# ScalarE's table sets loaded by hand in a mixer, attention and experts kernel

## The diff under test

The kernel now names the table set to load itself, and the compiler places no load. In the mixer the set that holds both exp and ln is loaded behind the silu of the convolution and serves the softplus and the next round's three exps; the silu set is loaded ahead of the silu of z and serves both silus. That is two loads per round in place of four. One set is loaded at the start, one ahead of attention's first exp, and one ahead of the experts' first gelu.

```diff
+LOG_EXP_SET, SILU_SET, EXP_SET, GELU_SET = (
+    "natural_log_exp_and_others", "silu_and_others", "exp_and_others", "gelu_and_others")
@@ mixer
         @block.scalar
         def _(act):
+            act.preload_act_table_set(LOG_EXP_SET)
             act.wait_ge(s_xT_in[0], 16)
...
             def silu_z(b):
+                act.preload_act_table_set(SILU_SET)
                 act.wait_ge(s_z, b.count(1, 1))
...
                 act.activation(sx[:, b.par, :, :], conv[:, :, :], ACT.Silu).then_inc(s_sx, 1)
+                act.preload_act_table_set(LOG_EXP_SET)
@@ attention
+
+            act.preload_act_table_set(EXP_SET)
 
             def exps(u):
@@ experts
+            act.preload_act_table_set(GELU_SET)
             x_high(Item(0, 0, X))
             run_steps(act, n_tiles, [(x_high_next, 0), (gelu, 0), (h_high, 0)], spare=3, per=X, peel=8)
```

## What the kernel has to compute

```python
def mixer(x):                                   # block 1
    z, xc, Bm, Cm, dtm = split(x @ in_proj_w.T)
    dt = softplus(Bm + dt_bias)                 # exp and ln
    xc = silu(causal_conv(xc, conv_w, conv_b))  # silu, 4 taps
    a_bar = exp(dt * -exp(A_log))               # exp
    y = scan(h = a_bar * h + B x; y = C h) + xh * D_param
    y = y * silu(z)                             # silu
    return rms_norm(y, norm_w) @ out_proj_w.T

x = layernorm(x + mixer(x))
x = layernorm(x + attention(x, ctx))            # block 2: exp in the softmax
x = layernorm(x + experts(x))                   # block 3: gelu, top 2 of 8
```

## Where the time went without the edit

| | before |
|---|---|
| median of 3 runs | 2327.06 us |
| lowest to highest | 2324.75 to 2331.25 us |
| profiled execution, span | 2326.5 us |
| TensorE busy (share of the span) | 2146.5 us (92%) |
| VectorE busy | 1713.8 us (74%) |
| ScalarE busy | 1443.8 us (62%) |
| GpSimd busy | 1150.5 us (49%) |
| mean granted TensorE clock | 0.945 |
| the mixer, 400 to 500 us: TensorE, VectorE, ScalarE, GpSimd busy | 92.07, 79.05, 74.20, 58.70 us |

### One profiled run, no edit

One profiled execution on the slowest core, in us unless ns is written; L12 is line 12 of the kernel. 1 busy time (PEld: TensorE's weight loads), 2 busy tenths in 40 slices (PEclk: granted clock), 3 DMA queues, 4 the chain that ended last, 5 costly groups with the idle time before them and its releaser, 6 DMA issues. The chain is left out here.

```text
span 2326.5 us, 53128 instructions
## 1 busy us (share of the span) xinstructions
PE 2146.5 (92%) x15740; PEld 1915.3 (82%) x15741; DVE 1713.8 (74%) x4450; ACT 1443.8 (62%) x3032; POOL 1150.5 (49%) x1376
## 2 busy tenths in 40 slices
PE   6989999898987897999999999999995999999968
PEld 5878888787876786888888888888885999999934
DVE  6877777777876324677776777767765999999956
ACT  6777777777775433666666666666662555555525
POOL 2556565555655001234343443433433777777767
PEclk9999999999998899999999999999997999999955
DMA  5443443434340353232222222222215877777558
GB/s 191 173 160 129 145 147 131 158 116 160 114 159 23 140 201 119 70 99 75 72 76 70 82 69 73 75 71 82 68 46 182 263 254 255 261 264 253 199 170 287
DMA packets 178776, 330.44 MB, mean 142 GB/s; under 512 B 26300, under 2 KB 52932, under 8 KB 178692
## 3 DMA queue, kind: packets, MB, share of 16 engines
q1 hardware_dynamic: 165732, 293.75, 38.2%
q0 software_dynamic: 12960, 35.67, 4.1%
HBM read 176.20 MB, written 153.15 MB: 142 GB/s over the span
## 5 line engine op out<-in xcount | busy, mean ns | idle before, releaser
L1604 ACT ACTIVATE b_wk_f<-b_ps_s,b_nmx 128x77 f32<-128x77 f32 x1024 | 233.6, 347 | 16.9 <-DVE b_nmx L1650 16.9
L620 DVE SCALAR_TENSOR_TENSOR a_conv<-a_xc_pad,a_cw,a_conv 128x256 f32<-128x256 f32 x384 | 219.5, 633 | 1.1 <-ACT a_conv L494 1.1
L1612 ACT ACTIVATE b_pT<-b_ps_pT 77x1024 f32<-77x1024 f32 x128 | 130.7, 1021 | 141.2 <-PE b_ps_pT L1510 141.1
L2071 ACT ACTIVATE c_hid<-c_ps_h,c_b_c 128x256 f32<-128x256 f32 x284 | 111.3, 475 | 161.2 <-PE c_ps_h L114 159.2
L2200 POOL DMA_INDIRECT made_scratch<-c_o_s,c_to x142 | 162.1, 1142 | 88.2 <-issue 45.7
L1875 POOL DMA_INDIRECT sent_scratch<-b_x_t,b_pos x128 | 128.5, 1004 | 141.9 <-DVE b_x_t L1746 102.0
L1666 DVE TENSOR_TENSOR k_wk_lo<-b_ps_oT,k_wk_lo 128x512 fp32r<-128x512 f32 x128 | 88.0, 688 | 130.4 <-ACT k_wk_lo L1618 105.1
L1595 ACT ACTIVATE b_qT<-b_ps_q,b_bq_s 128x256 f32<-128x256 f32 x256 | 107.5, 472 | 105.5 <-PE b_ps_q L114 104.3
L1891 POOL CAST w<-k_c_f 128x256 f32 (+1 forms) x32 | 15.0, 469 | 318.4 <-DMA k_c_f<-in_c_w 318.4
L112 PE MATMUL c_ps_o<-w,c_h_hi 128*128 x568 | 162.3, 286 | 5.5 <-DVE c_h_lo L2105 5.4
L113 PE MATMUL c_ps_o<-w,c_h_hi 128*128 x568 | 161.3, 284 | 0.0
(11 more groups left out here) (314 smaller groups left out, 7772.0 us busy)
## 6 DMA issues: line engine op xcount, KB each, us to landing
sent_scratch<-r_none SPq DMA_DIRECT2D x90, 780.0 KB, 6.1
b_wq_hi<-parts_scratch SPq DMA_DIRECT2D x18, 1024.0 KB
b_wq_lo<-parts_scratch SPq DMA_DIRECT2D x18, 1024.0 KB
k_wk_hi<-parts_scratch SPq DMA_DIRECT2D x18, 1024.0 KB
k_wk_lo<-parts_scratch SPq DMA_DIRECT2D x17, 1024.0 KB
d_got<-made_scratch SPq DMA_DIRECT2D x32, 512.0 KB, 4.9
keys_scratch<-k_k_s SPq DMA_DIRECT2D x8, 1232.0 KB, 4.7
b_kz<-keys_scratch SPq DMA_DIRECT2D x64, 154.0 KB, 2.8
```

The costliest lines, as they stand in the source:

```text
L620: dve.scalar_tensor_tensor(out=conv[:, m, :], in0=xc_pad[:, m, k:k + L], scalar=cw[:, m, k:k + 1], in1=conv[:, m, :], op0=ALU.mult, op1=AL ...
L1604: last = act.activation(pe_[:, u.par, c, :], s_scores[:, c // (C // GM), c % (C // GM), :], ACT.Exp, bias=nmx[:, u.par, c:c + 1])
L1612: act.activation(pT[:, u.par, :, :], ps_pT[0:LK, :, :], ACT.Copy).then_inc(s_pTc, 1)
L2071: last = act.activation(hid[:, t.par, T * m:T * m + T], ps_h[t.par][:, m // 2, T * (m % 2):T * (m % 2) + T], ACT.Gelu, bias=b1_c[:, head.p ...
```

## Measured

New time over old: 0.9951, so close to no change.

The changed kernel takes 2317.95 us, the kernel before 2328.66 us (medians of 17 runs each). The ratio is 0.9951, 95% interval 0.994 to 0.9963: 0.49% faster, about 11 us. The ratio leaves out single executions that stand far above the others of the same kernel (one of 2372 us before, three of 2391 to 2397 us after). The profiled execution has a span of 2313.3 us (before 2326.5). ScalarE is busy for 1367.2 us in place of 1443.8, so 76.6 us of work went and about a seventh of it shows in the time.

What follows compares the result with a forecast made beforehand. It took the cycle through TensorE, VectorE's last steps and the step sizes to bound the round, not ScalarE. 0.46 us a round over 32 rounds made 15 us, less one load ahead of attention 14: 2313 us, range 2295 to 2325.

Steps and rivals of the forecast that it cites:

- ScalarE does not bound the round, so most of the 82 us of loads is hidden: In the mixer's 32 rounds, two removed loads take 82 us off ScalarE, which itself waits and does not bound the round.
- the load ahead of ln gives 0.1 us a round: At VectorE's wait for ln, nearly off the path: 0.1 us a round, left out of the forecast sum.
- the load ahead of the exps counts only where the second decay exp does not wait for TensorE: At the decay exps: gain lost in 8 rounds of 13, where the second waits for TensorE; it counts in five.
- 1.2 us in each of the rounds in which the second decay exp does not wait for TensorE, those at full clock: At the second decay exp, in 5 rounds of 13: up to about 1.2 us each, 0.46 us a round.
- the rival that TensorE bounds these rounds too as soon as VectorE is earlier: In the five rounds of 13 TensorE bounds too; time stays near 2325 us. Within 0.3% was given 0.28.
- the larger gain that it left open: GpSimd's scaling of x, released earlier, might fall into VectorE's idle time and stop slowing it; no size given.
- The price of a load: On ScalarE, each removed table load was taken at 1283 ns.

## Afterwards

### Why the prediction was right, and where a size in it missed

The forecast was 2313 us (range 2295 to 2325), 14 us less than before; measured were 2317.95 us against 2328.66, a ratio of 0.9951 (0.994 to 0.9963), 11 us less. The direction and the mechanism held. The sum came near partly by luck: the pace of the rounds gives 0.26 us x 32 = 8 us where the forecast had 15, and the other 2 to 3 us of the 11 are in no term of it.

**Main cause of the measured outcome.** In the mixer, the table load ahead of ScalarE's first exp of a round (L537 in the kernel before) delayed the two exps of the decay matrix behind it, the decay exps (L544). Without it the rounds in which TensorE keeps its full clock of 2.4 GHz are shorter: 22.16 us before, 21.59 after, in the mean. The rounds in which the granted clock falls to 0.93 over the round, because TensorE spends part of it at 1.2 GHz (0.50 of full speed from 420 to 422 us in the trace before), are as long as before (23.06 and 23.10 us in the mean). The pace over whole periods went from 22.75 to 22.49 us a round. With this load alone removed, and a load between exp and ln put back, ten rounds took 224.86 us, as in the changed kernel (224.87), and the kernel 0.9944 of the time before. Among executions at a granted clock of 0.946 or 0.947 that kernel and the changed one both have a median of 2316.0 us, the kernel before 2326.9, and the kernel with only the load ahead of ln removed 2324.3.

**Step: ScalarE does not bound the round, so most of the 82 us of loads is hidden.** Right. ScalarE lost 76.6 us of busy time and the kernel 11. Its idle time moved to the start of the round, to the wait for TensorE's cumulate matmul, the one that sums the step sizes: 54.9 us between 200 and 500 us, before 26.1.

**Step: the load ahead of ln gives 0.1 us a round.** Right as to the schedule. With only this load removed, and one load ahead of the exps put back, six mixed rounds took 136.42 and 136.47 us against 136.48 before, and two rounds at full clock 44.10 us against 44.3 with four loads. VectorE's step-size instructions there run beside GpSimd's last product of the round and end with it, ln early or late. Yet that kernel took 0.9949 and 0.9961 of the time before in two measurements, 12 and 9 us less, which 0.1 us x 32 = 3 us does not explain. At an equal granted clock of 0.946 or 0.947 it is indeed 3 us faster (2324.3 and 2326.9 us); 13 of its 21 executions ran at 0.949 or 0.950 (median 2316.6), and of the kernel before one in 53. I see that the clock goes with the rest of the gain, not why; this part is open.

**Step: the load ahead of the exps counts only where the second decay exp does not wait for TensorE.** Right, and shown by experiment as far as TensorE is concerned. In the changed kernel the second exp waits for TensorE in 13 rounds of 13, 14.1 us between 200 and 500 us, where it waited in 8 for 3.7: the gain of the first exp turned into this wait. With one of three products of the output projection left out, so that TensorE reaches the second decay matmul earlier, that wait fell to 1.5 us and the same change was worth 44.2 us (2314.04 to 2269.82). Two things limit what this shows. The cut also took VectorE's wait for the scan's matmuls down, from 8.3 to 0.8 us, so it relieved TensorE as a whole. And not all of the 44 us is shorter work: the rounds at full clock went from 22.31 to 20.76 us, but those at low clock stayed (22.07 and 22.25 us) and fell in number from 13 to 4 of 28, for a reason that was not tested.

**Step that missed in size: 1.2 us in each of the rounds in which the second decay exp does not wait for TensorE, those at full clock.** It was 0.57 (22.16 to 21.59), and these rounds were 10 of 28 in place of the 5 in 13 that were counted. I counted the whole removed load, though the next two limits stood close behind, in TensorE. The chain of one such round shows it; the first two lines are of the kernel before, the last two of the changed one:

```profile
446.46 1.01 ACT L544 ACTIVATE a_e_x<-a_p 128x1024 f32<-128x1024 f32 x1
...
454.11 0.68 DVE L731 TENSOR_TENSOR a_off_r<-a_p,a_rc 128x512 f32<-128x512 f32 x1
```

```profile
439.63 1.03 ACT L548 ACTIVATE a_e_x<-a_p 128x1024 f32<-128x1024 f32 x1 [0.28 <-PE a_p L409]
...
447.76 0.69 DVE L736 TENSOR_TENSOR a_off_r<-a_p,a_rc 128x512 f32<-128x512 f32 x1 [0.22 <-PE a_p L444]
```

Reckoned from the start of the cumulate matmul (435.93 us in the trace before, 430.00 after), the second decay exp began 10.53 us into the round before and 9.63 after, 0.90 us earlier, since it now stood 0.28 us for TensorE; VectorE's off_r instruction, behind the scan's matmuls, began at 18.18 before and 17.76 after, only 0.42 us earlier, since TensorE's matmuls of the scan held it. The prediction named the rival that TensorE bounds these rounds too as soon as VectorE is earlier; it did so by half. Of the larger gain that it left open, from GpSimd's scaling of x no longer slowing VectorE, nothing came in these rounds: the convolution beside the scaling took 4.03 us before and after.

**Terms that were left out.** The share of rounds at low clock fell from four in six to six in ten, as the dips of the clock met the shorter rounds in another pattern; at about 1.5 us between the two kinds of rounds that is about 0.1 us a round. The profiled start was 2.3 us shorter, up to the third round's step sizes, and the phases behind the mixer 4.0 us. These small parts differ by as much where nothing in them was changed (the third round's step sizes at 71.62 and 69.15 us in two profiles of the kernel with only the load ahead of ln removed; 1591 to 1595 us behind the mixer in the profiles of four kernels with the same code there), so no cause can be read from them. With all four loads back, but placed by hand, the kernel took 0.9985 (0.9964 to 1.0007) of the time before: hand placement by itself gives no gain that can be told from none.

**The price of a load.** The forecast took 1283 ns for each, from the trace, and that was right. The Trainium skill, "ScalarE: Activation LUTs", section "What ACT_TABLE_LOAD costs", gives the same 1283 ns and adds a drain of about 1380 ns to each switch, 2.66 us together. This case's trace agrees with the first number and shows none of the second: before the change a load began at 408.14 us and the exp behind it at 409.44, and the next load at 409.67, 0.02 us behind the end of that exp. The measurement decides: a switch cost 1.30 us here. The same two rounds later in that trace:

```profile
453.78 1.28 ACT L577 ACT_TABLE_LOAD   x1
455.07 0.22 ACT L577 ACTIVATE a_v_ex<-a_v_na 128x16 f32<-128x16 f32 x1
455.31 1.28 ACT L581 ACT_TABLE_LOAD   x1
```

### What to carry to other kernels

Before you price a removed cost, find for each kind of round what stands next behind it, and subtract its wait; here half of the price went to TensorE (1.2 us was reckoned, 0.57 came). Where a clock or another state makes two kinds of rounds, count them apart, take paces over whole periods of their pattern, and do not compare sums of single profiles. When a change moves the time less than it should, relieve the suspected next limit in both kernels: if the same change is then worth more (44 us in place of 11), that engine was it. When a time and a pace disagree, group the executions by their granted clock before you credit the edit: here a gain of 9 to 12 us was 3 at an equal clock.

### What the runs showed of the hardware that was not expected

A VectorE instruction on 128x16 elements (the step sizes' v_sp) took 0.14 us ahead of GpSimd's product of 128x512 elements and 0.68 to 1.19 us beside it, and ended within about 0.1 us of its end. The convolution's four instructions of VectorE took 1.67 us together alone and 4.03 beside GpSimd's scaling of x. The Trainium skill, "GPSIMD Engine Reference", section "Specifications", says that GpSimd's SBUF interfaces are shared with VectorE, with contention when a VectorE instruction has two SBUF inputs. Both kinds of instruction here have two, so the trace agrees; it adds that a tiny instruction can last nearly as long as a whole GpSimd product (1.27 us).

The mean granted clock of one kernel differed between its executions (0.946 to 0.950 with only the load ahead of ln removed), and its time with it (about 2324 to about 2317 us). No experiment here told what decides it.
